# Seven edits at the seams of an attention and feed-forward kernel: earlier fetches, another bank, other orders, five products on GpSimd

## What was changed

1. The second bias is fetched at step `NT + 13` after the last `m_mm`, into the place of `kvb` and `kvT`, not at `NT + 16` after the last q projection; the sixth buffer of W2 takes its old place. The last quarter of W1 is fetched at `NT + 11`, not `NT + 12`.
2. Wq's fold goes to bank 4, one tile later, half of it ahead of V's projection and half behind.
3. A tile is transposed in the step in which it was normalised (`t + 3` for `t + 2`).
4. The products of q with the sum of k for tiles 48, 50, 52, 54 and 56 go from VectorE to GpSimd.
5. W2's last three groups sum the first tile ahead of the second; that tile's last scaling goes to VectorE, and the last tile is scaled, added and stored in halves.

```diff
+ON_POOL = range(TAIL, NT - 7, 2)
-        w2r = [... (80, 84, 88, 92, 190.25, 194.5)]
+        w2r = [... (80, 84, 88, 92, 190.25, 104)]
-        b2t = sb("b2t", 104, D, F32)
+        b2t = sb("b2t", 194.5, D, F32)
 # TensorE
-            def fold_q(t, n):
+            def fold_q(n):
...
-                pe.wait_ge(sem("ka"), 2 * t + n % 2 + 1)
+                    pe.wait_ge(sem("te"), 8)
+                else:
+                    pe.wait_ge(sem("foldQ"), n)
...
-                    i = pe.matmul(bk[n % 2][:, c * 128:c * 128 + 128], lhsT=stq[:, o:o + 128], rhs=pbb,
+                    i = pe.matmul(bk[4][:, c * 128:c * 128 + 128], lhsT=stq[:, o:o + 128], rhs=pbb,
...
-                    elif 7 <= t < 15:
-                        pe.wait_ge(sem("foldQ"), 2 * (t - 7) + hf + 1)
...
                     k_proj(t)
+                if 7 <= t < 15:
+                    fold_q(2 * (t - 7))
                 if t < NT:
                     v_proj(t)
-                if 6 <= t < 14:
-                    fold_q(t, 2 * (t - 6))
-                    fold_q(t, 2 * (t - 6) + 1)
+                if 7 <= t < 15:
+                    fold_q(2 * (t - 7) + 1)
...
-                if g >= LAG:
+                if LAG <= g < NG:
                     w2_mm(g - LAG)
...
+            for q, s2 in ((NG - 3, 0), (NG - 2, 0), (NG - 3, 1), (NG - 1, 0), (NG - 2, 1), (NG - 1, 1)):
+                w2_mm(q, (2 * s2, 2 * s2 + 1))
 # VectorE: q_den reduces what GpSimd wrote where r is in ON_POOL
+                if r in ON_POOL:
+                    ready = sem("prodG"), ON_POOL.index(r) + 1
                 else:
                     q_product(r)
...
-            for s2 in range(2):
-                y_add(NBLK - 1, s2)
+            y_norm_last()
+            y_add(NBLK - 1, 0)
+            for hf in range(2):
+                y_add_last(hf)
 # ScalarE (fold_q_out follows fold_q)
             for s2 in range(2):
                 y_square(NBLK - 1, s2)
-                y_norm(NBLK - 1, s2)
+            for hf in range(2):
+                y_norm_last(hf)
 # GpSimd
+            def q_product(r):
+                if r == TAIL:
+                    p.wait_ge(sem("kvmm"), NT)
+                    p.wait_ge(sem("kso"), 2 * BCORE)
+                else:
+                    p.wait_ge(sem("dsum"), r - 1)
+                p.tensor_tensor(out=q_prod(r), in0=q_feat(r), in1=ksbc, op=ALU.mult)._wait_ge(
+                    sem("qe"), 2 * r + 2).then_inc(sem("prodG"), 1)
...
             for t in range(NT, NT + 11):
+                if t - 18 in ON_POOL:
+                    q_product(t - 18)
 # SyncE
                 elif n == 5:
-                    y.wait_ge(sem("mmm"), 64)
+                    y.wait_ge(sem("qmm"), 2 * NT)
...
-                if 8 <= t + 2 < NT:
-                    transpose_x(t + 2)
+                if 8 <= t + 3 < NT:
+                    transpose_x(t + 3)
...
-                if t in (NT + 2, NT + 6, NT + 10, NT + 12):
+                if t in (NT + 2, NT + 6, NT + 10, NT + 11):
...
-                if t == NT + 16:
-                    y.wait_ge(sem("qmm"), 2 * NT)
+                if t == NT + 13:
+                    y.wait_ge(sem("mmm"), 64)
                     y.dma_start(out=b2t, in_=b2_d.to_broadcast([128, D])).then_inc(sem("b2"), 16)
...
+            y_store(NBLK - 1, 0)
+            for hf in range(2):
+                b = slice(hf * 512, hf * 512 + 512)
+                y.wait_ge(sem("add"), NT + hf)
+                y.dma_start(out=ytile[NT - 1][:, b], in_=rr[1][:, b]).then_inc(sem("o1"), 16)
```

More of the change, by code:

```diff
@@ L124, in build_program @@
         msb = sb("msb", 64, 8 * D, BF16)
-        w2r = [sb(f"w2r{i}", k, 2 * D, BF16) for i, k in enumerate((80, 84, 88, 92, 190.25, 194.5))]
+        w2r = [sb(f"w2r{i}", k, 2 * D, BF16) for i, k in enumerate((80, 84, 88, 92, 190.25, 104))]
         rr = [sb(f"rr{i}", 96 + 4 * i, D, F32) for i in range(2)]
@@ L169, in sum_done @@
         def sum_done(j, n):
-            return 11 * j + 8 + n
+            return 11 * j + ((7, 8, 10, 11)[n] if j == NBLK - 1 else 8 + n)
         def m_stored(s, c):
@@ L378, in w1_mm, with w2_mm @@
                 ins.then_inc(sem("w1mm"), 1)
-            def w2_mm(q):
+            def w2_mm(q, ns=range(4)):
                 j, i = divmod(q, NQ)
-                for n in range(4):
+                for n in ns:
                     s2, hf = divmod(n, 2)
@@ L531, in q_product @@
             def q_product(r):
[L533 to L537, removed]
+                if r:
+                    v.wait_ge(sem("dsum"), r - 1 if r >= TAIL else r)
+                if r % 16 == 0:
+                    v.wait_ge(sem("kso"), 2 * (r // 16) + 2)
                 if r == NT - 7:
@@ L540, in q_product @@
                 v.tensor_tensor(out=q_prod(r), in0=q_feat(r), in1=ksbc, op=ALU.mult)._wait_ge(
-                    sem("qe"), 2 * r + 2).then_inc(sem("prodP"), 1)
+                    sem("qe"), 2 * r + 2).then_inc(sem("prod"), 1)
             def q_den(r):
[L544 to L550, removed]
+                if r in ON_POOL:
+                    ready = sem("prodG"), ON_POOL.index(r) + 1
                 else:
                     q_product(r)
+                    ready = sem("prod"), r + 1 - sum(k < r for k in ON_POOL)
                 if r >= 2:
@@ L555, in q_den @@
                 v.reduce_sum(out=den[r % 2], in_=q_prod(r).rearrange("p (h j) -> p h j", h=16), axis=AX)._wait_ge(
-                    *((sem("prod"), r + 1) if r < TAIL else (sem("prodP"), r - TAIL + 1))).then_inc(sem("dsum"), 1)
+                    *ready).then_inc(sem("dsum"), 1)
             def q_norm(r):
@@ L670, in y_add, with y_norm_last, y_add_last @@
                     sem("nrm"), m + 1).then_inc(sem("add"), 1)
+            def y_norm_last():
+                m = NT - 2
+                v.tensor_scalar(out=rr[0], in0=rr[0], scalar1=col(35), scalar2=col(36), op0=ALU.mult,
+                                op1=ALU.add)._wait_ge(sem("fr"), 7 * m + 7).then_inc(sem("nrm"), 1)
+            def y_add_last(hf):
+                a = slice(hf * 512, hf * 512 + 512)
+                v.tensor_tensor(out=rr[1][:, a], in0=rr[1][:, a], in1=xr[(NT - 1) % 6][:, a],
+                                op=ALU.add)._wait_ge(sem("nrm"), NT + hf).then_inc(sem("add"), 1)
             v.memset(one, 1.0).then_inc(sem("vinit"), 1)
@@ L817, in fold_q_out @@
                 hf, d = divmod(n, 8)
-                a.copy(out=wqp[:, d * D + hf * 512:d * D + hf * 512 + 512], in_=bk[n % 2])._wait_ge(
+                a.copy(out=wqp[:, d * D + hf * 512:d * D + hf * 512 + 512], in_=bk[4])._wait_ge(
                     sem("foldqmm"), n + 1).then_inc(sem("foldQ"), 1)
@@ L850, in q_out @@
                         a.wait_ge(sem("qn"), r - 1)
-                        if r - 2 >= TAIL:
-                            a.wait_ge(sem("prodP"), r - 2 - TAIL + 1)
                     a.activation(out=q_feat(r)[:, hf * 512:hf * 512 + 512], in_=bk[q_banks(r)[hf]],
@@ L943, in y_norm, with y_norm_last @@
                              bias=col(o + 8))._wait_ge(sem("fr"), 7 * m + 7).then_inc(sem("nrm"), 1)
+            def y_norm_last(hf):
+                b = rr[1][:, hf * 512:hf * 512 + 512]
+                if hf == 0:
+                    a.wait_ge(sem("nrm"), NT - 1)
+                a.activation(out=b, in_=b, func=AF.Identity, scale=col(44),
+                             bias=col(45))._wait_ge(sem("fr"), 7 * NT).then_inc(sem("nrm"), 1)
             def gelu_k(g, h):
@@ L1003, in _ @@
                     q_seed(t - 17)
+                if 7 <= t < 15:
+                    fold_q_out(2 * (t - 7))
                 if t < NT:
                     v_out(t)
-                if 6 <= t < 14:
-                    fold_q_out(2 * (t - 6))
-                    fold_q_out(2 * (t - 6) + 1)
+                if 7 <= t < 15:
+                    fold_q_out(2 * (t - 7) + 1)
                 if t == NT:
@@ L1298, in _ @@
                         load_x2(m)
-                if t in (NT + 2, NT + 6, NT + 10, NT + 12):
-                    i = (NT + 2, NT + 6, NT + 10, NT + 12).index(t)
+                if t in (NT + 2, NT + 6, NT + 10, NT + 11):
+                    i = (NT + 2, NT + 6, NT + 10, NT + 11).index(t)
                     if i == 0:
@@ L1357, in _ @@
                     load_q(J + 1)
+            y_store(NBLK - 1, 0)
[3 more added lines that the diff above has]
+                y.dma_start(out=ytile[NT - 1][:, b], in_=rr[1][:, b]).then_inc(sem("o1"), 16)
             for s2 in range(2):
-                y_store(NBLK - 1, s2)
-            for s2 in range(2):
-                y.wait_ge(sem(f"o{s2}"), 16 * NBLK)
+                y.wait_ge(sem(f"o{s2}"), 16 * NBLK + 16 * s2)
     return nc
```

## The program it belongs to

```python
x = x + layernorm(attn(layernorm(x)))          # x: 32 x 2048 x 1024
x = x + layernorm(ffn(layernorm(x)))

def attn(x):    # 16 heads of 64
    Q, K, V = heads(x @ Wq.T + bq), heads(x @ Wk.T + bk), heads(x @ Wv.T + bv)
    Qf = relu((Q * 64**-0.25) @ P.T) + 1e-6;  Kf = likewise from K
    KV, Ksum = einsum('bhnf,bhnd->bhfd', Kf, V), Kf.sum(axis=2)
    denom = einsum('bhnf,bhf->bhn', Qf, Ksum) + 1e-6
    out = einsum('bhnf,bhfd->bhnd', Qf, KV) / denom[..., None]
    return out @ Wo.T + bo

def ffn(x):     # w1: 1024 x 4096, w2: 4096 x 1024; fix() rounds to multiples of 1/256
    h = fix(x @ w1 + b1)
    h = fix(piecewise_linear_gelu(h))          # 33 breakpoints
    return fix(h @ w2 + b2)
```

## Baseline

| what | us |
|---|---|
| time, median of 3 (lowest to highest) | 2797.7 (2796.91 to 2799.63) |
| profiled execution: its own time; span of the slowest core; spans of all 8 | 2799.23; 2797.4; 2786.7 to 2797.4 |
| TensorE matmul busy | 2740.3 (98% of the span) |
| VectorE busy; ScalarE; GpSimd | 2148.8 (77%); 1901.5 (68%); 479.8 (17%) |
| VectorE busy from 700 to 800 us, in five stretches of 20 | 19.45, 19.38, 18.53, 18.32, 17.87 |
| TensorE busy in the same stretches | 18.35, 19.29, 18.85, 16.12, 12.14 |
| longest wait of TensorE's L374 for a piece of W1 | 2.3 |
| TensorE's last matmul ends; the span ends | about 2785.8; 2797.4 |

### Profiler output for the unedited kernel

The page is one execution under the profiler, slowest core; times in us unless marked ns, Lnnn a source line. Parts: engine busy times, 40 slices in busy tenths (PEclk is TensorE's granted clock), DMA queues, the critical chain, the costliest instruction groups (busy, mean ns, idle before and its releaser), DMA issues.

```text
span 2797.4 us, 50141 instructions; the slowest of 8 cores (2786.7 to 2797.4 us)
## 1 busy us (share of the span) xinstructions
PE 2740.3 (98%) x17224; PEld 1661.4 (59%) x17224; DVE 2148.8 (77%) x2709; ACT 1901.5 (68%) x3095; POOL 479.8 (17%) x1096
## 2 busy tenths in 40 slices
PE   7999999999989999999999999999999999999998
PEld 4444444444456666666666666666666666666665
DVE  6767777776977777777887787777887787778877
ACT  2223323333668888878888888888888888888886
POOL 1111111111001111121111111221111112211111
PEclk9999999999999999999999999999999999999999
DMA  8577866674746666676666657665666665666654
GB/s 248 146 119 141 145 116 148 133 149 91 216 135 184 204 182 181 181 198 182 185 191 204 186 182 210 181 181 174 190 198 203 194 203 168 183 182 188 193 181 151
DMA packets 326471, 491.54 MB, mean 176 GB/s; under 512 B 208464, under 2 KB 208592, under 8 KB 325712
## 3 DMA queue, kind: packets, MB, share of 16 engines
q1 hardware_dynamic: 315920, 469.47, 58.5%
q0 software_dynamic: 10304, 18.88, 5.2%
HBM read 400.19 MB, written 71.30 MB: 169 GB/s over the span
## 4 chain that ended last, share of the span: by engine, by line
PE 90%; DVE 3%; DMA 3%; issue 1%; SPq 1%; ACT 1%; POOL 0%; DVEq 0%; ACTq 0%; POOLq 0%
PE bk L374 31%; PE bk L392 31%; PE bk L354 8%; PE bk L257 7%; PE bk L278 7%; PE bk L289 5%; DMA xnT<-xn 1%; PE bk L306 1%; SPq L1214 1%; DMA w2r<-w2scr 0%; DVE den L555 0%; DMA wkf<-wk_n 0%; DVE prod L540 0%; PE bk L341 0%; DVE qn L568 0%
## 5 line engine op out<-in xcount | busy, mean ns | idle before, releaser
L374 PE MATMUL bk<-xnF,w 128*128 128x256 bf16 x8192 | 938.0, 273 | 12.9 <-ACT kbuf L959 7.9
L392 PE MATMUL bk<-w2r,yb 128*128 128x512 bf16 x4096 | 925.5, 379 | 1.5 <-DMA w2r<-w2scr 1.5
L374 PEld LDWEIGHTS bk<-xnF,w 128*128 128x128 bf16 x8192 | 802.1, 98 | 162.0 <-issue 14.9
L959 ACT ACTIVATE kbuf<-bk,b1s 128x256 int32<-128x256 f32 x1024 | 426.6, 472 | 355.5 <-PE bk L374 355.2
L392 PEld LDWEIGHTS bk<-w2r,yb 128*128 128x128 bf16 x4096 | 400.7, 98 | 437.7 <-issue 2.0
L639 DVE TENSOR_TENSOR y1b<-y1b,y0b 128x1024 f32<-128x1024 f32 x256 | 312.7, 1221 | 249.0 <-ACT y1b L978 245.0
L644 DVE TENSOR_TENSOR jbi<-jbi,y1b 128x1024 f32<-128x1024 int32 x256 | 313.6, 1225 | 8.8
L648 DVE SCALAR_TENSOR_TENSOR jbi<-jbi,y0b 128x1024 f32<-128x1024 f32 x256 | 313.2, 1223 | 6.6
L970 ACT ACTIVATE segb<-kbuf,cst 128x1024 int32<-128x1024 int32 x256 | 295.3, 1154 | 7.3
L978 ACT ACTIVATE y1b<-segb,cst 128x1024 f32<-128x1024 int32 x256 | 291.2, 1138 | 0.0
L976 ACT ACTIVATE y0b<-segb 128x1024 f32<-128x1024 int32 x256 | 270.1, 1055 | 4.1
(11 more groups left out here) (105 smaller groups left out, 2336.2 us busy)
## 6 DMA issues: line engine op xcount, KB each, us to landing
w2r<-w2scr SPq DMA_DIRECT2D x512, 512.0 KB, 4.9
xr<-xin SPq DMA_DIRECT2D x128, 512.0 KB, 8.1
yout<-rr SPq DMA_DIRECT2D x64, 512.0 KB, 3.3
qscr<-qn SPq DMA_DIRECT2D x64, 256.0 KB, 6.1
w2scr<-w_d POOLq DMA_DIRECT2D x32, 256.0 KB, 6.7
mscr<-mst SPq DMA_DIRECT2D x32, 256.0 KB, 6.0
msb<-mscr SPq DMA_DIRECT2D x16, 512.0 KB, 7.8
wkf<-wk_n SPq DMA_DIRECT2D x4, 1024.0 KB, 12.0
```

The costliest lines, as they stand in the source:

```text
L374: ins = pe.matmul(HB[a][:, sub * 256:sub * 256 + 256], lhsT=w1[:, d * FF + fc * 128:d * FF + fc * 128 + 128], rhs=xnF[j % 2][:, d, :], sta ...
L392: ins = pe.matmul(ACC[n], lhsT=yb[q % 3][:, f * 256 + s2 * 128:f * 256 + s2 * 128 + 128], rhs=w2r[pr % 6][:, (f % 2) * D + hf * 512:(f % 2 ...
L959: ins = a.activation(out=kbuf[g % 2][:, o:o + 256], in_=HB[h][:, sub * 256:sub * 256 + 256], func=AF.Identity, scale=256.0, bias=b1s[:, fc ...
```

## On the chip

The edit hardly moved the run time (-0.44%).

The changed kernel took 2787.3 us (median of all seven executions) against 2797.7 us, 10.4 us less. Three of these seven, on one whole die, and two of the seven before were slowed, so that the ratio and every median from here on are of the undisturbed executions alone: 2785.5 us after and 2797.7 us before, 12.2 us less, a ratio of 0.9956 with a 95% interval of 0.9942 to 0.9969. The profiled execution took 2787.31 us, its cores' spans 2775.2 to 2785.8 us. The experiments are compared by stretches of their profiled executions. A seed is ScalarE's writing of a bias into a bank before TensorE sums into it, so TensorE has to wait for it.

What follows compares the result with a forecast made beforehand. TensorE was taken as the bound, busy 2740.3 of 2797.4 us. Transition 7, transposes 5.5, fold 2.5 and end 3 sum to 18 us, of which 17 were kept: 2781 us, range 2774 to 2789.

Steps and rivals of the forecast that it cites:

- The second bias, forecast 8 us: Before the fourth W1 group: the 7.9 us wait falls to about 1.5, its 32 matmuls from 5.55 to 3.66 us.
- 6 us given back to the late rows of x: Second stage's start: TensorE, some 13 us sooner, waits for the second block's rows of x; 6 us taken back.
- 5.3 us from the tail: Tail of q: 2.3 us from W1's last piece, about 3 us of seed waits from five products leaving VectorE.
- Up to 2.8 us it hides: GpSimd's product in the tail: a length of up to 2.8 us each was claimed to stay hidden.
- W1's last piece, 2.3 us: In the tail: the wait for the last piece of W1 goes, 2.3 us.
- Transposes, 5.5 us: First stage: transposes issued one tile sooner remove 4.7 us of waits and one slow group behind the longest, 5.5 us.
- The fold, 2.5 us: Wq's fold in its own bank: gives 2.5 of the 2.7 us of waits.
- The end, 3 us: Kernel's end: an earlier square of the last tile, with half stores, gives 3 us.
- The strongest way to slower: Tail's products on GpSimd: at 9 us each, five add about 30 us, time about 2810 us; slower by over 0.2%: 0.04.

## Afterwards

### Why the prediction was right on the whole, and which steps failed

The time, 2787.3 us, lies in the forecast range (2774 to 2789), on the forecast side, 6.3 us above the forecast 2781; the median of 2785.5, with which the single edits below are compared, is 4.5 above it. The main cause of the gain is the second bias: with its fetch alone put back to where it was, the stretch from the first W1 group to the eighth grew from 54.7 to 62.0 us, by 7.35 of the 11.7 us by which the cores' mean span had shrunk, and the time rose by 7.7 us, from 2785.5 to 2793.2 (medians of four executions each).

- **The second bias, forecast 8 us before anything is given back: right.** The wait before the fourth W1 group fell from 7.86 to 1.35 us and its 32 matmuls from 5.55 to 3.65 us.
- **6 us given back to the late rows of x: right mechanism, wrong size.** The forecast set all of TensorE's gain, 13 us with the tail's part in it, against that load as if the load stayed where it was. It moves along: it was issued 28.8 us behind the first W1 group, and 29.2 us before the change (means of the cores). So only what was gained behind that group counts, 6.7 and 1.9 us from the bias, and of this TensorE lost 1.0 us to its wait for the output projection behind the load (mean of the cores, at most 2.3).
- **5.3 us from the tail (2.3 for W1's last piece, 3 for five products moved to GpSimd): wrong, and the step that failed most.** The tail, the last 16 tiles of q before the second stage, grew by 2.4 us. The products were not slow, 2.12 us each, as the forecast allowed; but VectorE's instructions with two inputs in SBUF, and the one-input normalisation of x, stood still until the product beside them had ended: 2.95 us for 1.22, 0.98 for 0.17, 2.60 for 0.81. VectorE saved 6.1 us of products and lost 6.3. With the products alone back on VectorE the tail was 68.7 us again, as before the change, and the time fell by 2.0 us, from 2785.5 to 2783.5 (medians of four executions each). Over all traced runs the tail is 1.5 us longer with the products on GpSimd (means of four runs and of two), and one place accounts for nearly all of it: the first scaling of q that stood still made TensorE's first wait for a seed (ScalarE's writing of the bias into the bank) 2.34 us long where it is 1.88, and behind it the next 16 matmuls took 5.2 to 5.3 us instead of 3.61 on 19 of 32 cores, and on none with the products on VectorE. That makes 0.46 us of wait and 19/32 of 1.65 us, 1.4 us together (an estimate from these numbers). "Up to 2.8 us it hides" priced the product and forgot the engine it shares with.
- **W1's last piece, 2.3 us: the wait went and nothing was won.** Fetched late again it cost 1.06 us of wait on the mean, while waits for seeds fell by 0.95. Why one took the other's place stays open. Before the change VectorE was 19.4 of 20 us busy from 700 to 740 us, so that it may set the tail's pace whichever wait is seen; no run shows it.
- **Transposes, 5.5 us: the waits went, the size was that of one core.** The 4.7 us was read on the slowest core; the mean over the cores was 1.4. The stretch behind the first q projection shrank by 1.2 us, that ahead of it by 3.7, of which the fold has 2.7. That the other cores waited less stands in the same trace of before. The slowest core's excess over the mean span was 5.6 us before (2797.4 to 2791.8) and 5.6 after (2785.8 to 2780.2).
- **The fold, 2.5 us: right.** From 80 to 160 us TensorE's idle time fell from 2.84 to 0.13 us (mean of the cores). It was not tried alone, nor were the transposes; the traces show only that these waits are gone.
- **The end, 3 us: half.** 1.27 us came. The last square started 2.3 us sooner, but VectorE's scaling and addition of the other tile made GpSimd's two tiny operations 0.70 and 1.17 us long, where 0.19 is usual. With those two instructions cut to 8 of their 1024 columns another 1.05 us went.
- **The strongest way to slower** named the right place, GpSimd's product, and the wrong price: its own length instead of what it does to VectorE.

That the forecast came out near is in part luck, since two misses met: the tail gave 7.7 us less than forecast, and the rows of x took about 5 us less. What is left of the miss is mostly the transposes and the end, which gave less than forecast.

### What to carry to other kernels

Before work is moved from VectorE to GpSimd, read what VectorE runs beside it: an instruction with two SBUF inputs, or the one-input normalisation, stood still here until GpSimd's had ended, and five moved products gave back all they saved. Price a longer wait of TensorE with the matmuls behind it: 0.46 us more of it was followed by a loss of 1.65 us on 19 of 32 cores. A wait taken away can come back under another name, as the one for W1's last piece did, so judge a fetch by the stretch and not by its wait. Read a wait on every core before it is put into a sum, and hunt the fetch whose late arrival holds two engines in a row: one DMA moved by three steps gave most of this gain.

### What the runs showed of the hardware

- Exclusion between VectorE and GpSimd works both ways, by who is first: GpSimd's product of 128x1024 took 2.12 us, and 3.07 when VectorE's scaling had begun 0.14 us sooner; operations on 128x1 went from 0.19 to 1.17 us.
- After 4.55 us of idle time TensorE's next 16 matmuls took 6.18 us instead of 3.62, at a mean granted clock of 0.58 (of 2.4 GHz), so partly at its lower level of 1.2 GHz; the stall cost half as much again, 2.56 us. Before the change the group behind the 7.86 us ran at 0.64 and took 5.55 us, and after it, behind 1.35 us, at 1.00 and 3.65. It isn't the length alone: on one core 2.71 us in front of that q projection left its 16 matmuls at 3.61 us, on another 1.97 us was followed by 5.30. In front of the tail's first delayed q projection a wait of 2.33 to 2.35 us was followed by slow matmuls on 19 of 32 cores (0.68 to 0.70 over 5.3 us), one of 1.87 to 1.94 us on none of 24.
- The half stores at the end (256 KB) landed no sooner than a whole one: from the end of the last half's addition to the end of the span it took about 3.6 us, and 3.3 with the whole tile's store before the change.
